# Three kinds of small operation moved to VectorE, a new issue order on every engine, and the empty rows stored in halves

**Trace summary.** How to read it: one execution, slowest core, us unless ns; L and a number is a source line. 1 busy time by engine, 2 the same in 40 slices (tenths; PEclk the granted TensorE clock), 3 DMA queues, 4 the chain that set the end, 5 groups by cost and what they waited for, 6 DMA issues and landing times.

```text
span 441.8 us, 20697 instructions
## 1 busy us (share of the span) xinstructions
PE 419.1 (95%) x8460; PEld 343.7 (78%) x8460; DVE 269.9 (61%) x972; ACT 304.1 (69%) x553; POOL 312.6 (71%) x451
## 2 busy tenths in 40 slices
PE   7999999999999999999999999999999999969981
PEld 3868888887979788879787878878787647859981
DVE  6756466656666665657475646675756873836641
ACT  4997678787878787878777787887667236435530
POOL 5456467767778788879797978787879853535662
PEclk8999999999999999999999999999999999969998
DMA  8464221200000010201111110101110563971010
GB/s 249 148 217 150 75 76 50 76 10 9 8 29 28 28 51 27 58 23 56 39 42 45 33 57 22 57 22 57 40 35 22 171 189 100 376 257 37 31 49 16
DMA packets 29718, 33.85 MB, mean 77 GB/s; under 512 B 2882, under 2 KB 26951, under 8 KB 29624
## 3 DMA queue, kind: packets, MB, share of 16 engines
q1 hardware_dynamic: 26120, 23.76, 16.9%
q0 software_dynamic: 3072, 8.37, 5.3%
q10 hardware_dynamic: 432, 0.40, 0.3%
HBM read 15.69 MB, written 16.91 MB: 74 GB/s over the span
## 4 chain that ended last, share of the span: by engine, by line
PE 84%; DMA 4%; issue 3%; DVE 2%; ACT 2%; another core or an unknown queue 2%; POOL 1%; POOLq 0%; SPq 0%; ACTq 0%; DVEq 0%
PE own L483 8%; PE turns L409 6%; PE own L488 6%; PE turns L534 6%; PE turns L567 6%; PE turns L410 5%; PE turns L411 5%; PE turns L885 5%; PE turns L558 5%; PE turns L496 4%; PE turns L523 4%; PE turns L583 4%; PE turns L584 3%; PE turns L588 3%; PE turns L540 3%
## 5 line engine op out<-in xcount | busy, mean ns | idle before, releaser
L2064 POOL TENSOR_TENSOR PM<-PR,visible 128x512 f32<-128x512 f32 x64 | 82.7, 1295 | 16.8 <-ACT PR L1003 16.5
L2073 POOL TENSOR_TENSOR OL<-O,OH 128x512 fp32r<-128x512 f32 x60 | 76.5, 1286 | 7.7 <-ACT OH L1010 7.4
L997 ACT ACTIVATE PR<-own 128x1024 f32<-128x1024 f32 x64 | 65.3, 1020 | 14.6 <-DVE own L1360 14.5
L1003 ACT ACTIVATE PR<-PR 128x1024 f32<-128x1024 f32 x64 | 67.1, 1055 | 0.4
L1360 DVE COPY_PREDICATED own<-before,turns 128x512 f32<-128x512 uint32 x56 | 38.8, 693 | 33.7 <-PE turns L496 33.4
L983 ACT ACTIVATE Q<-turns 128x512 f32<-128x512 f32 x64 | 37.8, 594 | 20.5 <-PE turns L496 14.4
L1386 DVE STREAM_TRANSPOSE sumsT<-turns 128x512 f32<-128x512 f32 x32 | 22.9, 716 | 44.1 <-PE turns L540 44.1
L2122 POOL DMA_INDIRECT sorted_rows<-PAY,slot_i x32 | 35.0, 1094 | 18.3 <-issue 11.1
L483 PE MATMUL own<-Q,K 64*32 64x256 f32 x1024 | 43.6, 383 | 3.2 <-ACT PR L997 2.6
L1010 ACT ACTIVATE OH<-O 128x512 fp32r<-128x512 f32 x64 | 38.5, 622 | 8.3 <-DVE O L1410 6.4
L1410 DVE TENSOR_TENSOR O<-turns,R 128x512 f32<-128x512 f32 x64 | 42.1, 682 | 3.0 <-PE turns L567 1.7
(11 more groups left out here) (217 smaller groups left out, 1146.7 us busy)
## 6 DMA issues: line engine op xcount, KB each, us to landing
sorted_rows<-empty_row SPq DMA_DIRECT2D x8, 776.0 KB, 4.5
out_dram<-PAY SPq DMA_DIRECT2D x32, 64.0 KB, 1.7
w_stage<-w_dram SPq DMA_DIRECT2D x16, 128.0 KB, 3.5
PR<-sorted_rows SPq DMA_DIRECT2D x2, 776.0 KB
x_sb<-sorted_rows SPq DMA_DIRECT2D x2, 776.0 KB
x_sb<-x_dram SPq DMA_DIRECT2D x3, 512.0 KB, 4.5
O<-w_dram SPq DMA_DIRECT2D x4, 256.0 KB, 3.0
Q<-sorted_rows SPq DMA_DIRECT2D x1, 776.0 KB, 5.4
```

Of the source, the lines that this page charges most:

```text
L997: act.activation(pr, own[:, :, :].rearrange("p a n -> p (a n)"), ACT.Tanh, scale=SCORE_SCALE).then_inc(tanhed, 1)
L1003: act.activation(pr, pr, ACT.Exp, scale=SOFTCAP).then_inc(exped, 1)
L2064: pool.tensor_tensor(PM[:, u % P_RING, NEAR_KEPT].rearrange("p (r n) -> p r n", n=HALF), PR[:, u % P_RING, NEAR].rearrange("p (r n) -> p r ...
L2073: pool.tensor_tensor(OL[:, t % 2, :, half], O[:, t % 2, :, half], OH[:, t % 2, :, half].bitcast(F32), ALU.subtract).then_inc(ol_done, 1)
```

**Timings so far.**

| what | value |
|---|---|
| time, median of 3 runs | 441.84 us (437.51 to 443.15) |
| the profiled execution's own time | 443.65 us, span 441.8 us |
| TensorE matmul busy | 419.1 us, 95% of the span |
| ScalarE busy | 304.1 us, 69% |
| GpSimd busy | 312.6 us, 71% |
| VectorE busy | 269.9 us, 61% |
| chain that ended last | PE 84%, DMA 4%, issue 3%, the rest under 3% each |
| mean granted TensorE clock | 0.984 of full speed |

**Computes.**

```python
def reference(x, Wq, Wk, Wv, Wo, Wg, W1, b1, W2, b2, c, wmod):
    mod = (silu(c) @ wmod).reshape(4, 6, 1, 128)
    sa, ca, ga, sb, cb, gb = (mod[:, j] for j in range(6))   # ga, gb kept at least 0.25 in size
    h = layernorm(x) * (1 + ca) + sa
    q, k, v = heads of h @ Wq.T, h @ Wk.T, h @ Wv.T          # 16 query heads, 4 key/value heads, D = 64
    s = 30 * tanh(q @ k.T / 8 / 30)
    p = softmax(where(i - 128 < j <= i, s, -1e30))
    x = x + ga * ((p @ v) @ Wo.T)
    h = layernorm(x) * (1 + cb) + sb
    idx = argmax(h @ Wg)                                     # 8 experts, gate = its softmax value
    slot = running count of earlier tokens of the same expert, dropped from 512 on
    return x + gb * gate * (relu(h @ W1[idx] + b1[idx]) @ W2[idx] + b2[idx])
```

**Patch.** Three kinds of small operation change engine: copying the projected keys out of PSUM (`keep_k`, ScalarE to VectorE), variance plus epsilon and the negated mean of the first norm (inside `rstd1_of` on GpSimd, to `vary1` on VectorE, now one tile at a time), and the one-hot row of the routing (`mark`, 28 of 32 tiles on GpSimd, now all on VectorE, written through a 3 x 3 view of nine columns). The issue lists of the four compute engines and of TensorE's banks are new; the pipeline's steady loop runs other distances between the stages. The fillers on zeros after the last attention tile go from a summed width of 37 blocks of 128 columns to 32. Each region of empty rows is stored in two halves: the second is issued once the first has landed. The loads of batches 2 and 3 of x are issued at other points of the SyncE queue. The matmuls that compute something are the same.

```diff
             def clear_rows(e):
                 if e == 0:
                     sp.wait_ge(consts, CONSTS)
-                sp.dma_start(sorted_v[e], empty_row[:, :].unsqueeze(1).to_broadcast([P, ST, ROW])).then_inc(empty_in, 16)
+                for half in range(2):
+                    if half:
+                        sp.wait_ge(empty_in, 32 * e + 16)
+                    n = slice(half * ST // 2, (half + 1) * ST // 2)
+                    sp.dma_start(sorted_v[e][:, n], empty_row[:, :].unsqueeze(1).to_broadcast([P, ST // 2, ROW])).then_inc(empty_in, 16)
...
-            def keep_k(k):
-                act.wait_ge(k_projected, k + 1)
-                if k >= K_RING:
-                    act.wait_ge(scored, 2 * (2 * (k - K_RING) + 2) + 2)
-                act.activation(K[:, k % K_RING, :, :], bank["k", k].rearrange("p (c n) -> p c n", c=2), ACT.Copy).then_inc(k_kept, 1)
...
+            def vary1(t):
+                dve.wait_ge(mv1_done, t + 1)
+                dve.tensor_scalar(var1[:, t:t + 1], mv1[:, t, 1:2], EPS, None, ALU.add).then_inc(var1_done, 1)
+                dve.tensor_scalar(minus1[:, t:t + 1], mv1[:, t, 0:1], -1.0, None, ALU.mult).then_inc(minus1_done, 1)
...
+            def keep_k(k):
+                dve.wait_ge(k_projected, k + 1)
+                if k >= K_RING:
+                    dve.wait_ge(scored, 2 * (2 * (k - K_RING) + 2) + 2)
+                dve.tensor_copy(K[:, k % K_RING, :, :], bank["k", k].rearrange("p (c n) -> p c n", c=2)).then_inc(k_kept, 1)
...
             def mark(t):
                 dve.wait_ge(at_done, t + 1)
-                if t == LAST - 3:
-                    dve.wait_ge(one_done, t)
-                dve.tensor_scalar(onehot[:, t, :], iota8[:, :], top_at[:, t, 0:1], None, ALU.is_equal).then_inc(one_done, 1)
+                dve.tensor_scalar(onehot_9[:, t, :].rearrange("p (a b) -> p a b", b=3), iota_9[:, :, 0:3], top_at[:, t, 0:1], None,
+                                  ALU.is_equal).then_inc(one_done, 1)
...
-                pool.wait_ge(mv1_done, 2 * k + 2)
-                pool.tensor_scalar(var1[:, s], mv1[:, s, 1], EPS, 1.0, ALU.add, ALU.mult).then_inc(var1_done, 1)
-                pool.tensor_scalar(minus1[:, s], mv1[:, s, 0], -1.0, None, ALU.mult).then_inc(minus1_done, 1)
-                pool.wait_ge(var1_done, k + 1)
+                pool.wait_ge(var1_done, 2 * k + 2)
```

More of the change, by code:

```diff
@@ L67 @@
 HOME_AT_ENDS = {
[L68 to L80, removed]
+    ("before", 1, 0): 1, ("before", 2, 0): 0, ("before", 3, 0): 0, ("before", LAST - 1, 0): 2, ("before", LAST, 1): 2,
+    ("count", 0): 3, ("count", LAST - 5): 2,
+    ("h2", 1): 3, ("h2", 2): 2, ("h2", LAST - 4): 2, ("h2", LAST - 3): 1,
+    ("k", 0): 4,
+    ("logits", LAST - 3): 0,
+    ("pv", 0): 4,
+    ("q", 0, 1): 2, ("q", 0, 2): 1, ("q", 0, 3): 1, ("q", 1, 0): 5, ("q", 1, 3): 0,
+    ("q", 2, 0): 0, ("q", 2, 2): 1, ("q", 2, 3): 3, ("q", BLOCKS - 1, 1): 0,
+    ("sums", LAST): 1,
+    ("v", 0): 2, ("v", 1): 2,
+    ("wo", BLOCKS - 3): 1, ("wo", BLOCKS - 2): 0, ("wo", BLOCKS - 1): 2,
+    ("x", 0): 3, ("x", 1): 0, ("x", 2): 3,
+    ("y", 1): 2, ("y", LAST - 5): 5, ("y", LAST - 2): 0,
 }
@@ L688, in program_pe @@
             score(4, 0)
-            for e in range(-6, TILES - 14, 2):
-                if is_tile(e + 6):
-                    out_project(e // 2 + 3)
-                if is_tile(e + 12):
[L694 to L698, removed]
-                if is_tile(e + 10):
-                    score(e + 10, 1)
+            out_project(0)
+            project_q(3, 0)
@@ new lines, in program_pe @@
+            turn_y(0)
+            score(4, 1)
+            attend(3)
+            correct(3)
+            score(5, 0)
+            turn_y(1)
+            project_q(3, 1)
+            for e in range(-8, TILES - 18, 2):
+                if is_tile(e + 14):
+                    project_k(e // 2 + 7)
+                    project_v(e // 2 + 7)
+                if is_tile(e + 16):
+                    project_q(e // 2 + 8, 2)
+                if is_tile(e + 7):
+                    score_experts(e + 7)
+                if is_tile(e + 2):
+                    count(e + 2)
+                if is_tile(e + 13):
+                    score(e + 13, 1)
+                if is_tile(e + 3):
+                    count(e + 3)
+                if is_tile(e + 16):
+                    project_q(e // 2 + 8, 3)
+                if is_tile(e + 18):
+                    turn_x(e // 2 + 9)
+                if is_tile(e + 12):
+                    attend(e + 12)
+                    correct(e + 12)
+                if is_tile(e + 14):
+                    score(e + 14, 0)
+                if is_tile(e + 8):
+                    turn_h2(e + 8)
+                if is_tile(e + 10):
+                    out_project(e // 2 + 5)
+                if is_tile(e + 16):
+                    project_q(e // 2 + 8, 0)
+                if is_tile(e + 8):
+                    score_experts(e + 8)
+                if is_tile(e + 10):
+                    turn_y(e + 10)
+                if is_tile(e + 14):
+                    score(e + 14, 1)
+                if is_tile(e + 13):
+                    attend(e + 13)
@@ L701, in program_pe @@
                 if is_tile(e + 9):
-                    attend(e + 9)
-                    correct(e + 9)
+                    turn_h2(e + 9)
                 if is_tile(e + 11):
[L705 to L714, removed]
@@ L729, in program_pe @@
[L729 to L735, removed]
+                    turn_y(e + 11)
+                if is_tile(e + 13):
+                    correct(e + 13)
+                if is_tile(e + 15):
+                    score(e + 15, 0)
+                if is_tile(e + 16):
+                    project_q(e // 2 + 8, 1)
@@ L737, in program_pe @@
+            project_k(BLOCKS - 2)
+            project_v(BLOCKS - 2)
+            score_experts(LAST - 10)
+            count(LAST - 15)
+            project_q(BLOCKS - 1, 2)
+            score(LAST - 4, 1)
+            project_q(BLOCKS - 1, 3)
+            count(LAST - 14)
+            attend(LAST - 5)
+            correct(LAST - 5)
+            score(LAST - 3, 0)
+            turn_h2(LAST - 9)
             out_project(BLOCKS - 4)
+            score_experts(LAST - 9)
             project_q(BLOCKS - 1, 0)
-            score_experts(LAST - 9)
@@ L743, in program_pe @@
             correct(LAST - 4)
+            turn_y(LAST - 6)
+            turn_h2(LAST - 8)
             score(LAST - 2, 0)
-            turn_h2(LAST - 8)
+            count(LAST - 13)
+            score_experts(LAST - 8)
+            project_k(BLOCKS - 1)
             project_v(BLOCKS - 1)
             project_q(BLOCKS - 1, 1)
[L748 to L751, removed]
             count(LAST - 12)
+            score(LAST - 2, 1)
+            turn_h2(LAST - 7)
             attend(LAST - 3)
-            score(LAST - 2, 1)
             correct(LAST - 3)
-            turn_h2(LAST - 7)
             score(LAST - 1, 0)
@@ L794, in program_pe @@
             turn_h2(LAST - 3)
+            run_between(2)
+            score_experts(LAST - 3)
+            run_between(4)
+            run_between(1)
+            count(LAST - 4)
+            run_between(3)
+            out_project(BLOCKS - 1)
+            run_between(1)
+            count(LAST - 3)
+            run_between(2)
+            turn_h2(LAST - 2)
             turn_y(LAST - 1)
+            turn_y(LAST)
             run_between(1)
[L797 to L801, removed]
             score_experts(LAST - 2)
@@ L1166, in program_act @@
+            for e in range(2, TILES - 8, 2):
+                if is_tile(e - 3):
+                    normalise2(e - 3)
                 if is_tile(e - 4):
                     keep_h2(e - 4)
-                if is_tile(e + 2):
-                    weigh(e + 2, 0)
+                if is_tile(e - 2):
+                    keep_y(e // 2 - 1)
+                if is_tile(e + 4):
+                    keep_q(e // 2 + 2, 0)
+                if is_tile(e):
+                    high_o(e, 0)
+                if is_tile(e + 2):
+                    expose(e + 2, 0)
+                    weigh(e + 2, 1)
+                if is_tile(e - 3):
+                    keep_h2(e - 3)
+                if is_tile(e + 2):
+                    expose(e + 2, 1)
+                if is_tile(e + 9):
+                    normalise1(e + 9)
+                if is_tile(e - 8):
+                    gate_row(e - 8)
+                if is_tile(e):
+                    high_o(e, 1)
+                if is_tile(e - 2):
+                    normalise2(e - 2)
+                if is_tile(e - 6):
+                    exp_gate(e - 6)
+                if is_tile(e + 4):
+                    keep_q(e // 2 + 2, 1)
+                if is_tile(e + 3):
+                    weigh(e + 3, 0)
+                if is_tile(e - 5):
+                    exp_gate(e - 5)
+                if is_tile(e + 1):
+                    high_o(e + 1, 0)
+                if is_tile(e + 6):
```

(284 more changed lines are left out.)

755 lines of the change are left out of this document (292 added, 463 removed).

**Estimate beforehand.** The prediction took TensorE to bound the kernel where the change acts. From 441.8 us it took 2.0 for softer waits and 0.7 for fillers, giving 439.1, rounded up to 439.5 us, range 434.5 to 444.5.

**Outcome.** The kernel now needs 1.4% more time.

The changed kernel takes 448.01 us (median of 10 runs, 445.2 to 449.56) against 443.13 us for the kernel before (10 runs on the same chip, 437.51 to 445.21). The ratio on record is 1.0143, with a 95% interval from 1.01 to 1.0186: slower by 1.4%. The medians alone differ by 4.9 us, 1.1%.

The account below looks back on a forecast made before the run.

Parts of the forecast that it names:

- These 250 us hold only 4.3 us in which a better order could put work: Pipeline: TensorE busy 29.09 of 30 us, 78.90 and 79.53 of 80, 58.17 of 60, leaving 4.3 us for reordering.
- The moves act off the path: Moved operations: GpSimd loses 9.3 us without TensorE gaining; VectorE's additions fit into 33.7 us of idle time before its merges.
- The prediction's rival: In-order VectorE: 8 of 16 key copies, about 0.69 us each, delay soft cap and score, adding 5.5 us; no separate chance.
- Two of the gaps' 4.3 us through softer waits: Pipeline, between score and soft cap: softer waits were to gain about 2 us of TensorE's 4.3 us of gaps.
- The fillers give 0.7 us: Fillers after the last attention tile: five width units fewer, at 0.28 us each, at most 1.4 us, half counted.
- The halved stores shorten no wait: Storing empty rows in halves spreads traffic over the first 45 us and shortens no wait that TensorE shows; no gain counted.
- The wait of 3.2 us among the experts may come or go with chance: Untouched expert code: TensorE's largest single wait, 3.2 us for ScalarE's relu output, may vary by chance; forecast rounded up.

**Why the prediction was wrong.**

It forecast 439.5 us within 434.5 to 444.5; the kernel took 448.01 us, and was slower by 1.4% where a gain of half a per cent was expected.

**The main cause.** The new order starts the indirect stores of GpSimd, which scatter each token tile's rows to the experts, at worse moments for TensorE. A store that starts at the beginning of a score stops TensorE's weight loads twice, by 0.3 and 0.6 us, and costs 0.8 us. Both kernels have one such store in each pair of tiles. In the kernel before it mostly starts 0.3 us later in the score, twice in a short one, and costs the scores 4.4 us between tiles 11 and 27 (seven stores), while the other store of each pair starts on 128-row projections. In the changed kernel it costs the scores 6.4 us (eight stores), and the other store of the pair reaches into the output projection, for 1.5 us more. Leaving out the scatters of the first 16 tiles took both kernels to the same time, 434.40 us for the changed one and 434.42 us for the one before. Between tiles 11 and 27 these scatters cost 9.1 us (173.59 - 164.45) in the changed kernel and 5.5 us (169.17 - 163.69) in the one before; by the times on one chip they cost 9.0 us (443.38 - 434.40, the changed kernel with the empty rows stored whole) and 4.6 us (439.06 - 434.42). Eight stores that share no buffer with anything cost 6.7 us when they start on the scores (440.68 us) rather than on the 128-row projections (434.01 us), and there they cost nothing that shows: the changed kernel without them took 434.40 us, on another chip.

**"These 250 us hold only 4.3 us in which a better order could put work": the step that failed.** It took TensorE's busy time for the time of its work, and with that it ruled out that an order could make the same matmuls slower at an equal busy share. From 120 to 340 us TensorE was busy for 216.6 of 220 us before and for 216.3 after, and yet the work of tiles 11 to 27 took 4.4 us longer. In the kernel before, the scatters alone hid some 5 us in that busy time, more than the 4.3 us of gaps that the prediction counted. The order of the engines decides at which matmul each scatter starts, and the prediction never asked where that was: its sum had no term for it.

**"The moves act off the path": right, to within 2 us.** VectorE's merges still had 28.4 us of idle time ahead of them (33.7 before). (The 61% given for VectorE is its share of the whole span; in the prediction's own stretches it was busy for 156.6 of 250 us, 63%, and nothing hangs on it.) The prediction's rival was that VectorE's key copies and norm steps delay merges and so the next score. Its first half came true: ScalarE's soft cap waited 31.6 us for merges, where it had waited 14.5 us. But that didn't slow TensorE noticeably, for without scatters the two kernels take the same time with all moves in place. The rival's 447.3 us is close to the measured time by luck.

**"Two of the gaps' 4.3 us through softer waits": not had.** Without the scatters, tiles 11 to 27 took 164.45 us in the new order and 163.69 us in the old, and the first expert began 1.8 us later in the new one. The times, 434.40 and 434.42 us, don't show these 1.8 us, which may be chance.

**"The fillers give 0.7 us": about 0.4.** Five units fewer took their busy time from 10.3 to 9.8 us, and from the last attention tile to the first expert it took 27.1 us where it had taken 27.5.

**"The halved stores shorten no wait": nothing speaks against it.** With whole stores the changed kernel reached the first expert at 375.49 us, and with halves at 375.44 us. The timed ratios to the kernel before, 1.0095 with whole stores and 1.0143 with halves, come from different chips and their intervals overlap, so a cost of the halves of up to some 2 us stays open.

**"The wait of 3.2 us among the experts may come or go with chance": so it did.** In the kernel before, ScalarE's relu was held there for 4.44 us by an unknown queue; the experts took 65.4 us in that profile and 61.4 us in the changed kernel's. This hid 4 of the 7.3 us that the changed kernel had lost by the first expert.

**What stays open.** Which resource the start of an indirect store and TensorE's weight loads share wasn't found. The Trainium skill (DMA: Bandwidth & Descriptors, SWDGE vs HWDGE vs iDMA) says that the descriptor rings of GpSimd's stores lie in SBUF and that GpSimd writes them itself. In this kernel the tiles Q and K, which the score's weight loads and matmuls read, lie in SBUF too. The first stop falls within the 1.0 us in which GpSimd is busy with the store; the second begins within it and ends 0.3 us after it. No run here varied the rings or the place of the operands, so that link is only a guess. Nor did a run tell the issuing of a store from the traffic that follows it.

**What to carry to other kernels.**

Where TensorE has no idle time left, look at the waits of its weight loads and at the time that the same piece of work takes, not at its busy share, and line up the gaps with what the other engines start at that moment. Put GpSimd's indirect stores where TensorE runs 128-row matmuls, not dense 64x32 tiles; here that was worth 0.8 us for each of them. But check the buffer that the store reads before it is moved: 2.9 us later was free for a store with its own buffer. For one whose row buffer a later tile wanted it cost 22 us (465.52 us, against 443.38 us on the same chip for the changed kernel with whole stores of the empty rows).

**What the runs showed of the hardware.**

- An indirect store of 128 rows on GpSimd (about 1.0 us on the engine) that starts 0.1 us ahead of a score of 64x32 matmuls stops its weight loads at 0.28 us for 0.3 us and at about 0.73 us for 0.6 us. A store from a constant tile to a scratch tensor has the same effect as one of the payload. Weight loads of the 128-row projections, which follow each other every 0.11 to 0.12 us, show no stop.
- The output projection, also of 128-row matmuls, lost 1.5 us in tiles 11 to 27 to the changed kernel's even scatters (24.9 against 23.4 us): 0.2 to 0.3 us each at five of seven, and nothing at the other two. So 128-row work isn't quite immune.
- A GpSimd multiply of about 0.8 us in the place of a scatter has no such effect. Those of seven even tiles ran during a score, and these scores took 1.22 to 1.28 us (1.00 for the short ones), as other scores do.
